# A ring of PSUM banks in a kernel of window attention and deformable convolution: four or seven banks in the steps without attention

### Which function is being tuned?

```python
x = x + _L0_conv_ref(_gn(x), ...)   # attention in 8x8 windows; keys and values
                                    # are sampled bilinearly at learned places
x = x + _L1_conv_ref(_gn(x), ...)   # deformable 3x3 convolution

# the second layer
off = conv3x3(x, w_off) + b_off            # 27 channels
offset, mask = off[:, :18], sigmoid(off[:, 18:])
val = v00*(1-wy)*(1-wx) + v01*(1-wy)*wx + v10*wy*(1-wx) + v11*wy*wx
val = val * mask                           # 9 taps per pixel
out = einsum('bckhw,ock->bohw', val, w) + b
return relu(batch_norm(out) * gamma + beta)
```

### What was edited?

In the steps with m >= 8 the ring has seven banks: the four, and SB0, SB0 + 1 and MISC, whose first use waits until the attention's last turned scores and last outputs have been evicted. A plan is made ahead for all steps: each result gets the next bank of the ring, and the wait for the result that used that bank last. With m < 8 the ring has the same four banks in the same order.

```diff
+        def rings():
+            plan = {}
+            last = {RING + x: (tab_ready, XC - TC + x + 1) for x in range(4)}
+            wider = {SB0: (pt_ev, B * NWS), SB0 + 1: (pt_ev, B * NWS), MISC: (o_out, B * NWS)}
+            at = 0
+            for m in range(B + 2):
+                for q in range(8 if m <= B else 1):
+                    mid = 2 <= q < 6
+                    edge, attn, unit, rows, tabs, n = shape(m, q, mid)
+                    banks = [RING + x for x in range(4)] + ([] if attn else list(wider))
+                    at = 0 if m == B and q == 0 else at
+                    here = plan[m, q] = {}
+                    for kind, i in order_of(unit, tabs, rows):
+                        bank = banks[at % len(banks)]
+                        at += 1
+                        here[kind, i] = (bank, last.get(bank) or wider[bank])
+                        last[bank] = {...}[kind]
+            return plan
...
             def quad(m, q, mid=False):
                 edge, attn, unit, rows, tabs, n = shape(m, q, mid)
-                order = ring_of(unit, tabs, rows)
-                at = {task: k for k, task in enumerate(order)}
-                bank = {task: RING + k % 4 for k, task in enumerate(order)}
+                bank = {task: b for task, (b, _) in plan[m, q].items()}
...
                 def free(task):
-                    k = at[task] - 4
...
+                    over, count = plan[m, q][task][1]
+                    pe.wait_ge(over, count)
                     pe.sem_inc(pe_turn, 1)
```

More of the change, by code:

```diff
@@ L86, with order_of @@
 WSPAN, NWEIGHT = spans(WEIGHT)
-def ring_of(unit, tabs, rows):
+def order_of(unit, tabs, rows):
     order = []
@@ L344, in shape @@
             return edge, attn, unit, rows, tabs, n
+        def rings():
[14 more added lines that the diff above has]
+                        here[kind, i] = (bank, last.get(bank) or wider[bank])
+                        last[bank] = {"pat": (pat_ev, n * 4 + i + 1), "wide": (wide_ev, n * (NE * KG) + i + 1),
+                                      "tall": (samp_ready, n * (NE * KG) + i + 1),
+                                      "val": ((val_dve, val_act)[i % 2], n * NP + i // 2 + 1),
+                                      "tab": (tab_ready, (m + 1) * XC + (q - 2) * 8 + i + 1),
+                                      "row": (d_ready, (n + 1) * (2 * NB) + i + 1) if i < 2 * NB else
+                                      (hy_ready, (n + 1) * NB + i - 2 * NB + 1)}[kind]
+            return plan
+        plan = rings()
         block = ctx.enter_context(nc.Block())
```

### What did one profiled run look like?

One profiled execution on the slowest core, in us unless ns is written; L12 is line 12 of the kernel. 1 busy time (PEld: TensorE's weight loads), 2 busy tenths in 40 slices (PEclk: granted clock), 3 DMA queues, 4 the chain that ended last, 5 costly groups with the idle time before them and its releaser, 6 DMA issues.

```text
span 6989.8 us, 154319 instructions
## 1 busy us (share of the span) xinstructions
PE 4721.6 (68%) x62060; PEld 2608.2 (37%) x62061; DVE 4301.6 (62%) x5672; ACT 2603.1 (37%) x4591; POOL 4401.5 (63%) x4258
## 2 busy tenths in 40 slices
PE   2344358887888788878887888788888878882100
PEld 1222234444444344444443444444444444442000
DVE  2554457776777777777776777777777763332121
ACT  1111124443444444444443444444444443331001
POOL 1777777777777777777777777777777730000520
PEclk8566569997999799989997999799989988875555
DMA  3122122212221222122212221222121110003126
GB/s 92 31 56 58 31 61 57 62 40 63 55 63 40 63 55 63 40 62 54 64 40 61 53 59 44 63 52 59 44 52 37 38 30 13 6 5 144 44 88 219
DMA packets 331931, 394.83 MB, mean 56 GB/s; under 512 B 78072, under 2 KB 213624, under 8 KB 328824
## 3 DMA queue, kind: packets, MB, share of 16 engines
q1 hardware_dynamic: 195576, 241.20, 11.8%
q0 software_dynamic: 135680, 143.93, 9.6%
HBM read 231.15 MB, written 152.11 MB: 55 GB/s over the span
## 4 chain that ended last, share of the span: by engine, by line
PE 39%; DVE 17%; POOL 11%; DMA 9%; issue 9%; DVEq 6%; ACT 5%; SPq 3%; PEldq 1%; ACTq 0%; PEld 0%; POOLq 0%
PE ps L1380 11%; POOL big L523 9%; PE ps L1391 6%; PE ps L1400 4%; PE ps L1414 4%; DMA big<-offs_dram 3%; PE ps L1264 3%; PE ps L1294 2%; DVEq L954 2%; SPq L374 2%; POOL big L544 2%; PE ps L1425 2%; DVE big L982 2%; PE ps L1366 2%; ACT big L653 2%
## 5 line engine op out<-in xcount | busy, mean ns | idle before, releaser
L523 POOL DMA_INDIRECT big<-kv_table,big x4096 | 4251.2, 1038 | 1423.2 <-issue 1238.6
L1380 PE MATMUL ps<-big,cst 32*64 32x256 f32 x18432 | 983.5, 435 | 359.5 <-ACT big L653 161.2
L982 DVE TENSOR_TENSOR big<-big,ps 128x512 f32<-128x512 f32 x1152 | 723.0, 683 | 724.8 <-PE ps L1380 722.6
L653 ACT ACTIVATE big<-ps 128x512 f32<-128x512 f32 x1152 | 604.0, 596 | 1107.7 <-PE ps L1380 1107.4
L1380 PEld LDWEIGHTS ps<-big,cst 32*64 32x64 f32 x18432 | 524.8, 148 | 944.3 <-issue 885.2
L1391 PE MATMUL ps<-big,wgt 128*128 128x512 f32 x1152 | 719.5, 715 | 0.0
L604 ACT ACTIVATE big<-big 128x1024 f32<-128x1024 f32 x256 | 270.6, 1057 | 912.7 <-DVE big L947 912.5
L1400 PE MATMUL ps<-big,wgt 128*128 128x512 f32 x1152 | 543.0, 619 | 30.4 <-DVE gm L823 22.3
L917 DVE TENSOR_TENSOR big<-big 128x1024 f32<-128x1024 f32 x256 | 314.2, 1227 | 352.4 <-DMA big<-kv_table,big 330.1
L1414 PE MATMUL ps<-big 64*32 64x144 f32 x16384 | 397.1, 324 | 137.7 <-DVE big L991 60.2
L1304 PE MATMUL ps<-cst,big 128*128 128x128 f32 x2048 | 322.1, 309 | 220.8 <-ACT big L604 220.8
(11 more groups left out here) (151 smaller groups left out, 6511.4 us busy)
## 6 DMA issues: line engine op xcount, KB each, us to landing
kv_table<-big SPq DMA_DIRECT2D x64, 1024.0 KB
big<-kv_table,big POOLq DMA_INDIRECT x4096
xn_dram<-big SPq DMA_DIRECT2D x8, 2112.0 KB
y_dram<-big SPq DMA_DIRECT2D x65, 256.0 KB, 2.1
big<-x SPq DMA_DIRECT2D x8, 2048.0 KB
big<-x SPq DMA_DIRECT2D x64, 256.0 KB
x_dram<-big SPq DMA_DIRECT2D x64, 256.0 KB
x_table<-big SPq DMA_DIRECT2D x16, 1024.0 KB, 4.1
```

The source lines that it names most:

```text
L523: pool.indirect_dma_start(gat[:, n % GB, s, :], None, kv_entries[m % 2], bass.IndirectOffsetOnAxis(ap=idx[:, j * NS + s:j * NS + s + 1], a ...
L653: act.activation(wide[:, r], ps[:, bank["wide", e * KG + r], :], ACT.Copy).then_inc(wide_ev, 1)
L982: dve.tensor_tensor(samp.rearrange("p (b m k) s -> p m b k s", b=NB, m=KG)[:, r, b:b + 2, k], wide[:, r].rearrange("p (b s) -> p b s", b=2 ...
L1380: ins = pe.matmul(ps[a * 64:(a + 1) * 64, bank[name, e * KG + r], b * NQ * PP:(b + 1) * NQ * PP] .rearrange("p (q s) -> p q s", s=PP), c(n ...
```

### How fast was the old version?

| | us |
|---|---|
| median of 3 runs | 6988.11 |
| lowest, highest run | 6981.9, 7016.78 |
| profiled execution, its own time | 6991.6 |
| its span | 6989.8 |
| PE busy | 4721.6 (68%) |
| DVE busy | 4301.6 (62%) |
| ACT busy | 2603.1 (37%) |
| POOL busy | 4401.5 (63%) |

### What happened to the run time?

The edit saved 1.0% of the run time.

The changed kernel took 6920.78 us (median of 5 runs, 6910.35 to 6943.37) against 7001.5 us for the kernel before in the same comparison (6981.9 to 7016.78). The ratio is 0.9896, 95% interval 0.9866 to 0.9926. The profiled execution took 6910.35 us, with a span of 6908.6 us where it was 6989.8 us.

A forecast was written before the change was run, and what follows sets the result against it. TensorE sets the pace in the nine steps after attention, and the ring makes it wait. Gains of 28 + 14 + 8 = 50 us gave 6938 us, range 6908 to 6966 us.

The forecast's parts named there:

- Where it acts: Only the last nine steps, two of them edge steps, about 5700 to 6290 us, after attention; earlier steps stay unchanged.
- The waits, forecast 50 us: Steps without attention: less TensorE waiting for ring banks, 28 us in ordinary steps, 14 and 8 us in edge steps.
- the ordinary steps: Seven steps without attention: 2.5 us from rows, patches and first wide spread, 1.5 us in the loop; 28 us in all.
- First edge step: First of the nine steps: spreads bounded by matmuls, but statistics chain and halo transfer beside them; 8 us gained.
- Last edge step: Last step: spread pairs fall from 6.75 us to the matmuls' 4.0 us, over five distances; 14 us gained.
- The clock: Steps without attention: if denser work brings 2.4 GHz back earlier, some 15 us more, outside the sum.
- The strongest rival: Joins before values and convolution: evictions follow one another, TensorE waits the same time; no gain, 6985 us; within 0.5% 0.22.

### Why was the prediction right, and which of its terms were too small?

The main cause of the measured gain is that TensorE no longer waits for the result four places back in its ring of PSUM banks. With seven banks, but with that wait put back, the kernel took 6985.63 us against 6991.02 us (ratio 0.9995, 0.9983 to 1.0007); with seven banks and the shorter wait the ratio is 0.9896 (0.9866 to 0.9926), and 0.9884 (0.9853 to 0.9915) when repeated. The traces put 77.2 us of gain in the steps without attention. Of these 36.5 us are idle time gone and 40.6 us busy time gone. The busy time holds both waiting that the records count as busy (the matmuls of the rows, at the pace of ACT's copies, went from 57.4 to 42.7 us) and TensorE's clock. By an estimate from the busy time at 1.2 GHz (191.1 us before, 133.2 after, of which 25.0 and 0.5 are rows) the clock is worth 17 to 29 us and the waits 48 to 60 us.

**Where it acts: right.** The forecast put all of the gain in the nine steps without attention. The trace has 77.2 us of the span's 81.2 there. The forecast counted from 6988.11 us, the median of three runs of the kernel before; in the comparison its median was 7001.5 us, so that the timed gain is 80.7 us.

**The waits, forecast 50 us: right in size.** The three terms were 28 us for the ordinary steps, 8 for the first edge step and 14 for the last; the estimate from the traces is 28 to 39, 8, and 12 to 13 us. In an ordinary step the forecast took 2.5 us for the rows, patches and first spreads and 1.5 us for the loop of spreads and taps. The second wide spread now starts 22.5 us after the convolution began, where it started 25.3 us after it, 2.8 us sooner. From that spread to the values it is 25.1 us where it was 28.2: 3.1 us, of which 1.8 are waits (4.2 us idle before, 2.4 after) and the rest is busy time, in which the clock was 0.91 and not 0.89.

**First edge step, forecast 8 us, measured 12.3 us.** The chain of statistics and the halo transfer beside the spreads was feared to hold the step back; the step came to its convolution 47.6 us after the reload of x, where it had been 59.9. Idle time gone is 7.8 us of it; about 4 us are the clock (busy at 1.2 GHz 24.4 us before, 16.5 after).

**Last edge step, forecast 14 us, measured 21.4 us.** The forecast took a pair of spreads from 6.75 to 4.0 us, bound by TensorE at 1.2 GHz. That path was wrong: the clock rose to 2.4 GHz, 24 matmuls took 1.15 us and not 2.0, and a pair took 2.62 us. Even there the ring of seven still made TensorE wait 0.6 us a pair, until the second product of the pair before had freed a bank.

**The clock, left out of the sum as "some 15 us more": the step that failed.** The sum of 50 us, and so 6938 us, priced waits alone at the clock that the trace before showed. The clock's gain was named as a condition and not added, and the condition came true: the mean granted clock in the part went from 0.79 to 0.85, worth 17 to 29 us by the estimate above. The range held since it was wide enough for both. A test shows how much a step can owe to the clock: with four banks, nine matmuls that nobody reads were added between the spreads of the last step. It became 9.1 us shorter, 67.9 us for 77.0, in one trace each, and from the second wide spread to the values the clock was 1.00 where it was 0.50. The reverse holds as well. With six banks TensorE idled less than with seven in the ordinary steps (38.3 us against 43.0), yet they took 17.9 us more, with a clock of 0.81 against 0.86. So the higher clock is no sure result of fewer waits: six banks removed the waits and left the clock where four banks had it (0.81 and 0.83 in the ordinary steps).

The Trainium skill, page "TensorE: Matmul & The Clock Gate", section "A second HAM failure mode: psum-queue depth-cycling", tells of a kernel that cycles through PSUM banks, idles briefly between groups of matmuls, and whose clock then goes back and forth between its two levels. The trace before agrees in part. In an ordinary step the granted clock was 0.95 from the convolution to the rows, 0.50 over the patches and first spreads, and 0.89 in the loop. But the last step, with waits of 1.2 to 1.5 us before its spreads, did not go back and forth: it stayed at 0.50 for 34.6 us.

**The strongest rival: fell.** It held that the evictions follow one another, so that TensorE, freed of the ring, would wait the same time before the values, for 6985 us. The wait for the last product before the values is indeed unchanged, 21.7 us before and 21.8 us after, but it did not grow. ACT and DVE do the same work in the same time and have room: DVE is busy 155.5 of the 389.1 us of the ordinary steps.

**What stays open.** Why the seventh bank lets the clock rise earlier than the sixth is not known. With six banks the first spreads start only 0.6 us later in a step, and the low level ends some 5 us later (on average 33.0 us after the convolution began, against 27.4); two traces of six banks (406.99 and 406.40 us for the ordinary steps) and two of seven (389.10 and 382.49 us) agree on the lengths. How the gain divides between waits and clock is an estimate, and the clock also moves by itself: with seven banks and the old wait, the one trace has the part 11.8 us shorter than before, with the idle time the same within 2.0 us and 21.6 us less busy time at 1.2 GHz, while the timed runs show no gain.

### What carries over to other kernels?

Where an engine waits in short pieces for buffers of a ring, and its clock depends on how busy it is, count the waits and then look at the granted clock of the same stretch: here the waits were worth 48 to 60 us and the clock 17 to 29 us more, while six banks, with as little waiting, got hardly any of the latter. Busy time can hide waiting too, where one matmul starts before the record of the last has ended: here the 24 matmuls of a step's rows went from 6.8 to 5.3 us. Banks that a phase has finished with are free depth for the next phase's ring; the test whether depth or placement helps is to keep the new banks and put the old wait back. Before pricing a loop after the change, take the time of its matmuls at both clock levels, and the round trip that the deeper ring still leaves: here 1.15 us of matmuls, 1.29 us of two products and 0.18 us of handovers, 2.62 us a pair, while the products alone keep DVE busy 1.88 us.

### What did the runs show of the hardware?

More work was faster: nine added 128x512 matmuls shortened a step by 9.1 us, as the granted clock stayed at 1.00 through its spreads and not at 0.50. They held the higher level and did not raise it, as it had risen before the first of them. But dense work is no guarantee. With six banks the last step ran its spreads almost without gaps and stayed at 0.50:

```profile
6194.24:6216.79 22.55, 18.83 (x241) 9.91 (x241) 9.41 (x15) 8.47 (x16) 0.00 (x0) 0.50 0.01 2
```

```profile
6194.24 9.53 PE L1382 MATMUL ps<-big,cst 32*64 32x256 f32 x120
6204.17 3.70 PE L1382 MATMUL ps<-big,cst 32*64 32x256 f32 x48 [0.40 <-DVE big L1008]
```

These are small matmuls (32 rows, 64 columns of the array). With seven banks the clock of the same stretch rose to 1.00 during the third spread after the patches, and it took 16.6 us. Large matmuls between the spreads did not raise it at once either: with six banks and nine 128x512 matmuls added, the step stayed at 0.50 for 13.6 us after the second patches. What tells these apart is not shown by these runs.
